# A weights' lift one state sooner on ScalarE, and TensorE's exponents ahead of transposes and gathering

**Trace summary.** The page is one execution under the profiler, slowest core; times in us unless marked ns, Lnnn a source line. Parts: engine busy times, 40 slices in busy tenths (PEclk is TensorE's granted clock), DMA queues, the critical chain, the costliest instruction groups (busy, mean ns, idle before and its releaser), DMA issues.

```text
span 87.1 us, 1746 instructions; the slowest of 8 cores (85.9 to 87.1 us)
## 1 busy us (share of the span) xinstructions
PE 73.4 (84%) x619; PEld 59.7 (69%) x619; DVE 65.1 (75%) x150; ACT 52.0 (60%) x117; POOL 54.4 (62%) x71
## 2 busy tenths in 40 slices
PE   2993999999989989395899999999799967868940
PEld 2982888556756967273779989779599944466930
DVE  2158559689997999694999999996459772799520
ACT  0842286676699759979979887886620322244030
POOL 6137997000799999999999999920005694362050
PEclk9999999999999999999999999999999999999999
DMA  0979100000368356500000000000000000000002
GB/s 13 173 113 295 51 0 0 0 8 8 89 162 204 105 176 127 115 0 0 4 8 0 0 0 0 0 0 8 0 0 0 0 0 0 0 4 0 8 0 60
DMA packets 3805, 3.76 MB, mean 43 GB/s; under 512 B 506, under 2 KB 2772, under 8 KB 3796
## 3 DMA queue, kind: packets, MB, share of 16 engines
q1 hardware_dynamic: 3236, 3.17, 14.3%
q10 hardware_dynamic: 560, 0.48, 3.3%
HBM read 3.50 MB, written 0.15 MB: 42 GB/s over the span
## 4 chain that ended last, share of the span: by engine, by line
PE 52%; DVE 14%; ACT 13%; POOL 7%; issue 6%; DMA 5%; POOLq 1%; ACTq 1%; DVEq 0%
PE bank L510 27%; PE bank L594 6%; DMA xs<-in_x 5%; ACT bank L424 4%; DVE hs L906 4%; ACT E L416 4%; ACT hc L432 3%; PE bank L607 2%; PE bank L553 2%; PE bank L544 2%; PE bank L536 2%; POOL sc L349 2%; POOL rs L344 2%; POOL sc L358 2%; DVE E L221 1%
## 5 line engine op out<-in xcount | busy, mean ns | idle before, releaser
L510 PE MATMUL bank<-ident 128*128 128x128 f32 x181 | 26.5, 290 | 4.5 <-ACT hc L432 2.8
L510 PEld LDWEIGHTS bank<-ident 128*128 128x128 f32 x181 | 21.9, 149 | 8.3 <-ACT hc L432 4.6
L906 DVE TENSOR_TENSOR_SCAN hs<-bank,h0T,dB 128x256 f32<-128x256 f32 x32 | 21.8, 731 | 0.8 <-ACT bank L424 0.5
L323 POOL TENSOR_TENSOR dB<-du,Bbc 128x512 f32<-128x512 f32 x16 | 20.2, 1274 | 0.0
L424 ACT ACTIVATE bank<-delta,negA 128x256 f32<-128x256 f32 x32 | 14.1, 478 | 3.6 <-DVE hs L906 3.6
L221 POOL TENSOR_TENSOR E<-E,duT 128x512 f32<-128x512 f32 x8 | 10.2, 1274 | 0.0
L416 ACT ACTIVATE E<-bank 128x512 f32<-128x512 f32 x16 | 9.0, 599 | 1.8 <-PE bank L594 1.8
L510 PE MATMUL bank<-ident,hs 128*128 128x128 f32 x64 | 9.7, 274 | 0.0
L510 PE MATMUL bank<-ident,hc 128*128 128x128 f32 x64 | 9.4, 273 | 0.0
L432 ACT ACTIVATE hc<-bank,Ct 128x256 f32<-128x256 f32 x21 | 8.8, 470 | 0.8 <-PE bank L510 0.8
L594 PE MATMUL bank<-diagA,rest 64*128 64x256 f32 x64 | 8.8, 399 | 0.3 <-ACT E L416 0.3
(11 more groups left out here) (156 smaller groups left out, 120.2 us busy)
## 6 DMA issues: line engine op xcount, KB each, us to landing
Bbc<-b_rows SPq DMA_DIRECT2D x7, 256.0 KB, 3.8
head<-in_head ACTq DMA_DIRECT2D x1, 320.0 KB, 6.2
Bbc<-b_rows SPq DMA_DIRECT2D x2, 128.0 KB, 3.8
wraw<-in_w_down SPq DMA_DIRECT2D x1, 176.0 KB, 5.4
xs<-in_x SPq DMA_DIRECT2D x1, 128.0 KB, 3.2
xs<-in_x ACTq DMA_DIRECT2D x1, 128.0 KB, 4.6
wraw<-in_w_gate SPq DMA_DIRECT2D x1, 128.0 KB, 5.2
wraw<-in_w_up SPq DMA_DIRECT2D x1, 128.0 KB, 5.0
```

Source lines behind the costliest of these rows:

```text
L323: nc.gpsimd.tensor_tensor(dB[:, state % HR], du1[:, :, :], row, ALU.mult).then_inc(S["dB_ready"], 1)
L510: return nc.tensor.matmul(out, src, ident[0:m, 0:m], start=start, stop=stop, is_transpose=True)
L906: nc.vector.tensor_tensor_scan(hs[:, state % HSR, dt], bank[DECAY[state % 2]][:, dt * W:(dt + 1) * W], dB[:, state % HR, dt], h0T[:, q, dt ...
```

**Old kernel.**

| | us |
|---|---|
| median of 3 runs (lowest, highest) | 88.59 (88.39, 88.68) |
| profiled execution, its own time | 88.85 |
| its span on the slowest core (core 3) | 87.1 |
| spans of all cores | 85.9 to 87.1 |
| PE busy (matmuls) | 73.4 (84%) |
| DVE busy | 65.1 (75%) |
| POOL busy | 54.4 (62%) |
| ACT busy | 52.0 (60%) |

**Task.**

```python
u, z = split(h @ in_proj_w)            # h: normed x, plus its own projection
u = silu(causal_dwconv(u, conv_w, conv_b))
dt, B, C = split(u @ x_proj_w)         # 8, 16 and 16 columns
delta = softplus(dt @ dt_w + dt_b)
dA[n] = exp(delta * A[n]);  dBu[n] = delta * B[n] * u      # n: 16 states
h[n] = dA[n] * h[n] + dBu[n]           # along the positions
y = sum_n h[n] * C[n] + u * D;  y = (y * silu(z)) @ out_proj_w
y = y * (y @ srw_w + srw_b);  x = x + norm(residual + res_scale * y)
# feed forward: q() rounds blocks of 16 to FP4 and scales back
g = silu(q(norm(x)) @ q(w_gate).T) * (q(norm(x)) @ q(w_up).T)
x = x + norm(q(g) @ q(w_down).T)
```

**Patch.** ScalarE's lifts of parts 0 and 1 move from steps 2 and 4 to steps 1 and 3 of its loop; part 2 stays at step 8. VectorE's rounding of part 0 moves from behind the scan of state 3 to behind that of state 2. Those of parts 1 and 2 stay behind the scans of states 5 and 9. On TensorE, `exponents(5)` moves from behind `turned_strip(1)` to ahead of it, and `exponents(6)` and `exponents(7)` move from behind `gathered` to ahead of it in steps 4 and 6. No instruction is added or removed.

```diff
@@ ScalarE, in the loop over s
-                if s in (2, 4, 8):
-                    part = (2, 4, 8).index(s)
+                if s in (1, 3, 8):
+                    part = (1, 3, 8).index(s)
                     act.wait_ge(S["wx_ready"], part + 1)
                     act.wait_ge(S["start_ready"], 2 if part < 2 else 3)
                     if part > 0:
@@ TensorE, in the loop over s
                 if ahead:
                     gathered(s - 3)
+                if s == 2:
+                    pe.wait_ge(S["E_ready"], 8 + s)
+                    exponents(4 + s // 2)
                 if s <= NS:
                     turned_strip(s - 1)
+                if s in (4, 6):
+                    pe.wait_ge(S["E_ready"], 8 + s)
+                    exponents(4 + s // 2)
                 if s >= 3 and not ahead:
                     gathered(s - 3)
-                if s in (2, 4, 6):
-                    pe.wait_ge(S["E_ready"], 8 + s)
-                    exponents(4 + s // 2)
@@ VectorE, in the loop over the states
-                if state in (3, 5, 9):
-                    part = (3, 5, 9).index(state)
+                if state in (2, 5, 9):
+                    part = (2, 5, 9).index(state)
                     dve.wait_ge(S["wM_ready"], part + 1)
```

**Forecast.** Bound by ScalarE from 33 to 42 us, then full VectorE and TensorE, with GpSimd's hand-overs fixed; 0.09 + 0.12 to 0.19 + 0.12 us gave 0.37, so 88.59 - 0.37 = 88.2 us, range 87.9 to 88.65.

**After the run.** The edit hardly moved the run time (-0.36%).

The changed kernel takes 0.9964 of the time of the kernel before, with a 95% interval from 0.9952 to 0.9976. That is 0.32 us of 88.69, the median of 20 runs of before; the median of 20 runs of the change is 88.43 us. The forecast was 0.37 us less and 88.2 us.

The account below looks back on a forecast made before the run.

Parts of the forecast that it names:

- likeliest case: Whole kernel: 0.37 us less, 88.2 us, with a chance of 0.62.
- ScalarE's waits: ScalarE, steps 2 and 4: waits for TensorE's exponents end, so by_C(3) starts 0.82 us sooner, at 39.95.
- the 0.25 and 0.57 us: ScalarE, steps 2 and 4: gains expected from no longer waiting for the exponents, summing to 0.82 us.
- The block of step 6: TensorE's chain from 41.65 to starts(2): same instructions in either order, so all 0.82 us sooner, starts(2) at 44.30.
- The rounding waits for nothing: VectorE, parts 0 and 1: waits of 0.65 and 1.26 us for lifts vanish; scan of state 6 starts at 40.1.
- GpSimd's floor: GpSimd, full from 25.08 to 57.06: scaled part 1 ready no sooner than 52.62, leaving 0.09 us of the gain.
- about 0.4 us: TensorE, ahead of its transposes of both weight parts: new waits for GpSimd of about 0.4 us or more each.
- the three terms: Gain left at part 1's transposes, 0.09 us; wait behind bias product, 0.12 to 0.19; slack before last strip, 0.12.
- all behind 60.15 moves by as much: Last strip's start onward: one chain over the engines, untouched by the change, gains the same 0.33 to 0.40 us.
- Rival 1: GpSimd takes everything up to part 1 and later slacks aren't real: 0.09 us less, 88.5 us; chance 0.24.
- Rival 2: Something counted as fixed isn't, so ScalarE's whole gain goes through: 0.82 us less, 87.8 us; chance 0.08.
- Rival 3: GpSimd waits for grown(10), now behind a lift, and can't catch up: slower, 88.9 us at 0.8 us; chance 0.06.

Follow-up runs that it names:

- e1: Kernel before with only the lifts and part 0's rounding moved, exponents not; ratio 0.9961 to before, 39.17 us from weight division to gating (before 39.52).
- e8: Kernel before with only TensorE's exponents moved and GpSimd scaling each weights' part ahead of the same step's dB; ratio 0.9944 to before.
- e10: Changed kernel with GpSimd scaling each weights' part ahead of dB and part 0's rounding back behind the scan of state 3; ratio 0.9909 to before.
- e5: Changed kernel plus a GpSimd copy into an unused tile just ahead of its scaling of part 1; ratio 1.0005 to the kernel before.
- e3: Changed kernel with GpSimd scaling each weights' part ahead of the same step's dB instead of behind it; ratio 0.9916 to the kernel before.
- e7: Kernel before with only the lifts and part 0's rounding moved, and GpSimd scaling each weights' part ahead of dB; ratio 0.9937 to before.

**Why the prediction was right, and where it was not.**

- **The time and its size.** Forecast 0.37 us less; the ratio says 0.32, the path 0.35. The likeliest case came, and the range held the median of 88.43.
- **ScalarE's waits.** Both are gone, and `by_C(3)` starts at 39.88 (39.95 was worked out). The sum held: the lifts stand ahead of `by_C(3)` in either order. But the step that gave the 0.25 and 0.57 us to the exponents, and nothing to the lifts, was wrong. e1 has the exponents where they were, and all of the first wait and 0.40 us of the second are gone: 0.97 and 1.29 us became 0.71 and 0.89. Work put into a wait removes it as well as an earlier supplier does.
- **The block of step 6 "moves as a whole by 0.82 us".** It did not. The step put a change of order on TensorE at nothing, and it costs 0.15 us (3.47 against 3.32). `starts(2)` came at 44.41, not 44.30. It had no effect on the time, because GpSimd took more than that away. So the time that came doesn't test the 0.82 us; only `starts(2)` does.
- **VectorE.** The rounding waits for nothing; the scan of state 6 starts at 40.19 (40.1). Right, and without weight for the time: e8 keeps 0.37 and 0.82 us of the waits for the lifts at no cost that shows, and in e10 the rounding's place makes no difference.
- **GpSimd's floor.** It is shown from both sides: 0.37 us later is 0.40 us more (e5), 1.2 us sooner is 0.36 us less (39.17 to 38.81, e3, with all parts sooner). The waits of "about 0.4 us" are 0.43 and 0.39.
- **The sum.** At part 1 0.06 us of the lead is left (the transposes end at 52.70 + 0.52 = 53.22 instead of 53.28), where 0.09 was put. The load behind the bias product moved from 55.12 to 54.87, 0.25 us, within the 0.21 to 0.28 worked out. The last strip moved by 0.40 (0.33 to 0.40). So the three terms measured 0.06, 0.19 and 0.15 us, for 0.09, 0.12 to 0.19 and 0.12. The statement that all behind 60.15 moves by as much missed a little: only 0.34 us reached the gating (61.84 to 61.50), as the loads behind the last strip start 0.44 us after it instead of 0.38.
- **Rival 1** (all given back) is excluded by the interval of the ratio, which ends at 0.9976. **Rival 2** (the gain goes through) did not come, but e3 shows its mechanism: 0.71 us instead of its 0.82. **Rival 3** did not come: GpSimd's product starts at 34.96 against 34.95. The rounding at its new place (33.85 to 34.98) cost GpSimd nothing: its instructions start at 33.72, 34.96 and 36.19, and in the kernel before at 33.72, 34.95 and 36.17.

The best kernels of the study are the change with GpSimd's scaling first, with or without the rounding's move: 0.992 and 0.991 of the time before. By the path, leaving TensorE's exponents where they were (e7) is as good.

**What to carry to other kernels.**

Before a gain on one engine is summed up, ask of each engine with no gap at all what it hands over downstream, and at what clock time: what is left of the gain behind such a hand-over is the room that it had (here 0.40 us at part 0 and 0.02 us at part 1), and only waits further on can add to that. Two edits that both remove one wait are worth the one, so each is priced alone and together. Where GpSimd is full, the order of its work is worth as much as its amount: a hand-over that others wait for goes ahead of work that can come later (in e3 three driving terms came 0.8 us later at no cost).

**What the runs showed of the hardware.**

TensorE's loads stand idle for 0.17 to 0.33 us where the shape of the stationary operand changes (64 rows, 128 rows, 32 columns), and a matmul group moved between two others of another shape cost 0.15 us with nothing added (3.47 against 3.32 us, e8 against e7 and the change against e1). I had not expected it, and it used up 0.15 of the 0.17 us that the earlier exponents gave TensorE.
